# Plain fp32 in the down product of a table-weight FFN, ternary weights by column half, and a new order of calls

## The diff under test

The down product of the first FFN is done in plain fp32: looked-up weights are copied whole from PSUM to `fd` by ScalarE and the gated values are written whole to `fh` by VectorE, so that `f_high`, `f_low` and the three low parts of the down weights are gone, and each product has one term in place of three. A semaphore of its own, `lk_down`, counts the finished down weights. Ternary pieces of the up projection hold one column half of gate and up for one half of the rows, in place of all of gate or all of up, and `t_up` waits for two pieces before tile 0 and for four before tile 4, where it waited for four before tile 0. The lists of calls of TensorE, VectorE, ScalarE and GpSimd are reordered; the list of TensorE is shown in whole where it differs, and of VectorE's the part around `p_norm(0, ...)`.

```diff
-        fd_hi = sb("fd_hi", [P, NF, D], F32R)
-        fd_lo = sb("fd_lo", [P, NF, D], F32R)
+        fd = sb("fd", [P, NF, D], F32)
...
-        fh_hi = sb("fh_hi", [P, NF, CH], F32R)
-        fh_lo = sb("fh_lo", [P, NF, CH], F32R)
+        fh = sb("fh", [P, NF, CH], F32)
...
-                    src = w_gu[q // 2 * P:(q // 2 + 1) * P, q % 2 * QC:(q % 2 + 1) * QC]
-                    dst = q_b[i][:]
+                    f, h = q % 2, q // 2
+                    src = w_gu[f * P:(f + 1) * P, :].rearrange("p (n c) -> p n c", n=2)[:, :, h * LC:(h + 1) * LC]
+                    dst = q_b[i][:].rearrange("p (n c) -> p n c", n=2)
...
-                s.activation(lookup_dst(l, fw_hi, fd_hi), lookup_bank(l), ACT.Copy)._wait_ge(mk_used, GROUPS * (l + 1)).then_inc(lk_hi, 1)
+                kind, c, f = LOOKUPS[l]
+                if kind == "D":
+                    s.activation(fd[:, 2 * c:2 * c + 2, :].rearrange("p m d -> p (m d)"), lookup_bank(l),
+                                 ACT.Copy)._wait_ge(mk_used, GROUPS * (l + 1)).then_inc(lk_down, 1)
+                else:
+                    s.activation(lookup_dst(l, fw_hi), lookup_bank(l), ACT.Copy)._wait_ge(mk_used, GROUPS * (l + 1)).then_inc(lk_hi, 1)
...
-                    act.wait_ge(f_lo[b], m - FR + 1)
+                    act.wait_ge(f_h[b], m - FR + 1)
                 s.activation(f_sh[b][m % FR][0:r, :], bank[F_BANK[b][m % 2]][0:r, 0:SEQ], ACT.Silu)._wait_ge(f_z[b], m + 1).then_inc(f_s[b], 1)
-
-            def f_high(m, b):
-                r = f_rows(m)
-                s.activation(fh_hi[0:r, m, seq(b)], f_sh[b][m % FR][0:r, :], ACT.Copy)._wait_ge(f_h[b], m + 1).then_inc(f_hi[b], 1)
...
-                    dst = tw[q // 2][:, q % 2 * QC:(q % 2 + 1) * QC]
+                    f, h = q % 2, q // 2
+                    dst = tw[f][:].rearrange("p (n c) -> p n c", n=2)[:, :, h * LC:(h + 1) * LC]
                 else:
                     m = (q - QGU) * QC // D
                     dst = td[:, m:m + QC // D, :].rearrange("p m d -> p (m d)")
-                s.activation(dst, q_c[q % 2][:], ACT.Copy)._wait_ge(q_add, q + 1).then_inc(q_out, 1)
+                src = q_c[q % 2][:].rearrange("p (n c) -> p n c", n=2) if q < QGU else q_c[q % 2][:]
+                s.activation(dst, src, ACT.Copy)._wait_ge(q_add, q + 1).then_inc(q_out, 1)
...
-                v.tensor_tensor(h, h, up, ALU.mult)._wait_ge(f_s[b], m + 1).then_inc(f_h[b], 1)
-
-            def f_low(m, b):
-                r = f_rows(m)
-                v.tensor_tensor(fh_lo[0:r, m, seq(b)], f_sh[b][m % FR][0:r, :], f32(fh_hi[0:r, m, seq(b)]),
-                                ALU.subtract)._wait_ge(f_hi[b], m + 1).then_inc(f_lo[b], 1)
+                v.tensor_tensor(fh[0:r, m, seq(b)], h, up, ALU.mult)._wait_ge(f_s[b], m + 1).then_inc(f_h[b], 1)
 
...
             def lookup(l, e):
                 w = lookup_width(l)
-                if e == 0 and l >= 2:
+                if e == 0 and l == NL - 1:
+                    pe.wait_ge(lk_down, 1)
+                elif e == 0 and l >= 2:
                     pe.wait_ge(lk_out, l - 1)
                 hit = mask[l % MR][:].bitcast(FP8).rearrange("p j (w e) -> p j w e", e=GROUPS)
...
             def f_down(m, b):
                 r = f_rows(m)
                 if m == 0:
-                    pe.wait_ge(lk_out, DOWN_DONE[0] if b == 0 else NL - 1)
+                    pe.wait_ge(lk_down, 1 if b == 0 else NF // 2 - 1)
                 elif b == 0 and m % 2 == 0:
-                    pe.wait_ge(lk_out, DOWN_DONE[m // 2])
+                    pe.wait_ge(lk_down, m // 2 + 1)
                 z = halves(bank[DOWN_BANK[b]])
-                last = products([(z[:, t, :], [(h[0:r, m, b * SEQ + t * P:b * SEQ + (t + 1) * P], w[0:r, m, :])
-                                             for h, w in ((fh_hi, fd_hi), (fh_hi, fd_lo), (fh_lo, fd_hi))])
-                                 for t in range(ST)], m == 0, m == NF - 1, f_lo[b], m + 1)
+                last = products([(z[:, t, :], [(fh[0:r, m, b * SEQ + t * P:b * SEQ + (t + 1) * P], fd[0:r, m, :])])
+                                 for t in range(ST)], m == 0, m == NF - 1, f_h[b], m + 1)
                 if m == NF - 1:
...
@@ -1292,7 +1260,7 @@
                 if t == 0:
                     pe.wait_ge(att_in, 16 * 4)
                 if t == 1:
-                    pe.wait_ge(lk_out, NL)
+                    pe.wait_ge(lk_down, NF // 2)
                 if t == 3:
...
 
             def t_up(m, b):
-                if (m, b) == (0, 0):
-                    pe.wait_ge(q_out, QGU)
+                if b == 0 and m % (NT // 2) == 0:
+                    pe.wait_ge(q_out, KT * (m // (NT // 2) + 1))
                 if m == 0:
                     pe.wait_ge(v_ok, b + 1)
...
-            ternary_sub(2)
-            ternary_add(2)
             add_to_x(2, 1)
+            s_recip(0)
             ln_stats(3, 2)
+            p_norm(0, 0)
+            p_norm(0, 1)
             ln_stats(3, 3)
             ln_mean(3, 2)
             ln_mean(3, 3)
-            s_recip(0)
-            p_norm(0, 0)
-            p_norm(0, 1)
             ln_var(3, 1)
             ln_shift(3, 1)
...
             first_lookup(1, 2)
             first_lookup(1, 3)
             lookup(1, 0)
+            lookup(1, 1)
             ln_turn(1, 0)
             ln_turn(1, 1)
-            lookup(1, 1)
             lookup(1, 2)
             gate(1, 0)
             gate(0, 0)
             lookup(1, 3)
             lookup(2, 0)
             lookup(2, 1)
-            ln_turn(1, 2)
             lookup(2, 2)
             lookup(2, 3)
-            ln_turn(1, 3)
             lookup(3, 0)
             lookup(3, 1)
             lookup(3, 2)
             lookup(3, 3)
             lookup(4, 0)
             lookup(4, 1)
+            lookup(4, 2)
+            lookup(4, 3)
+            ln_turn(1, 2)
+            ln_turn(1, 3)
             ternary_sum(0, 0)
             turn_back(0)
-            lookup(4, 2)
             gate(0, 1)
-            lookup(4, 3)
+            lookup(5, 0)
+            ternary_sum(0, 1)
+            lookup(5, 1)
             gate(1, 1)
-            lookup(5, 0)
-            lookup(5, 1)
-            ternary_sum(0, 1)
             lookup(5, 2)
             lookup(5, 3)
+            ternary_sum(1, 0)
+            lookup(6, 0)
+            lookup(6, 1)
             ln_turn(2, 0)
             ln_turn(2, 1)
-            lookup(6, 0)
-            lookup(6, 1)
             lookup(6, 2)
             lookup(6, 3)
+            ternary_sum(1, 1)
             f_up(0, 0)
             f_up(1, 0)
             lookup(7, 0)
             lookup(7, 1)
             lookup(7, 2)
             lookup(7, 3)
+            f_down(0, 0)
+            f_up(2, 0)
+            f_up(3, 0)
             lookup(8, 0)
             lookup(8, 1)
+            turn_back(1)
+            f_up(4, 0)
+            f_down(1, 0)
             lookup(8, 2)
             lookup(8, 3)
-            ternary_sum(1, 0)
-            turn_back(1)
-            f_up(2, 0)
-            f_up(3, 0)
-            f_up(4, 0)
-            f_down(0, 0)
-            f_down(1, 0)
+            f_down(2, 0)
             ln_turn(2, 2)
+            f_up(5, 0)
             ln_turn(2, 3)
-            f_up(5, 0)
-            f_down(2, 0)
             f_down(3, 0)
             f_down(4, 0)
+            ternary_sum(2, 0)
             f_up(0, 1)
+            f_up(1, 1)
+            ternary_sum(2, 1)
             f_down(5, 0)
-            f_up(1, 1)
-            ternary_sum(1, 1)
             f_down(0, 1)
             f_up(2, 1)
             f_up(3, 1)
+            f_up(4, 1)
             ln_turn(3, 0)
-            f_up(4, 1)
             ln_turn(3, 1)
-            ternary_sum(2, 0)
             f_down(1, 1)
             qk_product(0)
-            ternary_sum(2, 1)
             qk_product(1)
+            f_down(2, 1)
             f_up(5, 1)
-            f_down(2, 1)
             scores(0)
             f_down(3, 1)
             f_down(4, 1)
             f_down(5, 1)
             ternary_sum(3, 0)
             values(0)
+            ternary_sum(3, 1)
             weighted(0)
+            ternary_sum(4, 0)
             ln_turn(3, 2)
             ln_turn(3, 3)
-            ternary_sum(3, 1)
             attended(0)
             qk_product(2)
             qk_product(3)
-            ternary_sum(4, 0)
             values(1)
             scores(1)
             ln_turn(4, 0)
@@ -1492,21 +1460,21 @@
             t_up(7, 0)
             t_up(0, 1)
             t_up(1, 1)
-            t_sum(0)
             t_up(2, 1)
             t_up(3, 1)
+            t_sum(0)
             t_down(0, 1)
+            t_up(4, 1)
+            t_up(5, 1)
             t_down(4, 0)
             t_down(5, 0)
-            t_up(4, 1)
-            t_up(5, 1)
-            t_down(6, 0)
             t_up(6, 1)
             t_up(7, 1)
-            t_down(7, 0)
             t_down(1, 1)
             t_down(2, 1)
+            t_down(6, 0)
             t_down(3, 1)
```

(232 more changed lines are left out.)

70 lines of the change are left out of this document (28 added, 42 removed).

## The computation

```python
x = x + attn0(layernorm(x))    # gated linear recurrence
x = x + ffn0(layernorm(x))     # weights from a 16-entry table
x = x + attn1(layernorm(x))    # softmax over channels, head_dim 8
x = x + ffn1(layernorm(x))     # ternary weights, rms norm

def ffn0(x, lut, gate_idx, up_idx, down_idx):      # HIDDEN 256, INTER 688
    gate = einsum('bsh,oh->bso', x, lut[gate_idx])
    up = einsum('bsh,oh->bso', x, lut[up_idx])
    h = silu(gate) * up
    return einsum('bsh,oh->bso', h, lut[down_idx])

def ternary_quant(w, g=64):
    w = w.astype(bfloat16); w_g = w.reshape(-1, g)
    scale = clip(mean(abs(w_g), axis=-1, keepdims=True), 1e-08, None)
    w_hat = (clip(round(w_g / scale), -1, 1) * scale).reshape(w.shape)
    return w + stop_gradient(w_hat - w)

def ffn1(x, w_gate_up, w_proj):                     # H = 1024
    gate, up = split(einsum('bsd,hd->bsh', x, ternary_quant(w_gate_up)), 2, axis=-1)
    hn = rms_norm(silu(gate) * up)
    return einsum('bsh,dh->bsd', hn, ternary_quant(w_proj))
```

## The kernel as it stood

| | |
|---|---|
| time, median of 3 runs | 125.17 us (124.59 to 125.24) |
| profiled execution, own time | 124.33 us |
| its span, first to last instruction | 122.5 us (cores 122.0 to 122.5) |
| granted TensorE clock | 1.00 on all cores (one 0.999) |
| TensorE busy | 115.3 us (94%) |
| VectorE busy | 100.0 us (82%) |
| ScalarE busy | 81.9 us (67%) |
| GpSimd busy | 29.3 us (24%) |

### Its profile

The page is one execution under the profiler, slowest core; times in us unless marked ns, Lnnn a source line. Parts: engine busy times, 40 slices in busy tenths (PEclk is TensorE's granted clock), DMA queues, the critical chain, the costliest instruction groups (busy, mean ns, idle before and its releaser), DMA issues.

```text
span 122.5 us, 2850 instructions; the slowest of 8 cores (122.0 to 122.5 us)
## 1 busy us (share of the span) xinstructions
PE 115.3 (94%) x1055; PEld 87.5 (71%) x1055; DVE 100.0 (82%) x257; ACT 81.9 (67%) x165; POOL 29.3 (24%) x55
## 2 busy tenths in 40 slices
PE   3998998999999999999999998999969999999991
PEld 1354543554567579999994886756668999999990
DVE  2599989998789769699699998199589999778663
ACT  4103699967899755713499679733899969668820
POOL 6508930002000002001200103103200275427730
PEclk9999999999999999999999999999999999999999
DMA  3796097980000000000600501600070000000022
GB/s 34 161 273 185 13 130 198 254 171 25 3 0 5 0 0 5 0 0 0 83 11 0 82 4 15 73 0 0 0 91 0 0 0 0 0 3 5 0 83 88
DMA packets 5437, 6.11 MB, mean 50 GB/s; under 512 B 560, under 2 KB 4144, under 8 KB 5424
## 3 DMA queue, kind: packets, MB, share of 16 engines
q1 hardware_dynamic: 3792, 4.36, 13.8%
q0 software_dynamic: 1632, 1.57, 10.0%
HBM read 6.98 MB, written 0.52 MB: 61 GB/s over the span
## 4 chain that ended last, share of the span: by engine, by line
PE 82%; DVE 6%; DMA 4%; ACT 2%; issue 1%; SPq 1%
PE bank L1185 58%; PE bank L1234 16%; DMA xr<-L_attn_x 4%; PE bank L1202 3%; PE bank L1287 2%; PE bank L1366 1%; DVE mask L821 1%; DVE xr L923 1%; PE bank L1253 1%; ACT g_ta L458 1%; SPq L284 1%; DVE n_lo L790 1%; DVE xr L761 1%; DVE power L797 1%; DVE ln_st L766 1%
## 5 line engine op out<-in xcount | busy, mean ns | idle before, releaser
L1234 PE MATMUL bank<-mask,table 128*32 128x512 fp8e4 (+1 forms) x384 | 22.6, 376 | 0.5 <-DVE mask L821 0.5
L385 POOL TENSOR_TENSOR ln_rs<-ln_ve,minus_half 128x2 f32<-128x2 f32 x8 | 7.5, 938 | 46.1 <-DVE ln_ve L776 46.0
L1185 PE MATMUL bank<-n_hi,tw 128*128 128x256 f32 x64 | 16.6, 296 | 1.2 <-DVE n_lo L790 1.2
L1234 PEld LDWEIGHTS bank<-mask,table 128*32 128x32 bf16 x384 | 10.0, 94 | 10.4 <-issue 2.1
L1185 PE MATMUL bank<-n_lo,tw 128*128 128x256 f32 x64 | 15.7, 282 | 0.0
L1185 PEld LDWEIGHTS bank<-n_hi,tw 128*128 128x128 f32 x64 | 12.2, 190 | 2.0 <-DVE n_lo L790 1.8
L390 POOL TENSOR_TENSOR t_acc<-t_acc,t_sq 128x256 f32<-128x256 f32 x12 | 9.9, 822 | 15.2 <-ACT t_sq L533 14.4
L1185 PE MATMUL bank<-n_hi,fw_hi 128*128 128x256 f32 x44 | 13.3, 302 | 0.0
L1185 PE MATMUL bank<-n_hi,fw_lo 128*128 128x256 f32 x44 | 12.4, 282 | 0.0
L1185 PE MATMUL bank<-n_lo,fw_hi 128*128 128x256 f32 x44 | 12.4, 282 | 0.0
L1185 PEld LDWEIGHTS bank<-n_lo,tw 128*128 128x128 f32 x64 | 12.2, 191 | 0.1
(11 more groups left out here) (140 smaller groups left out, 307.5 us busy)
## 6 DMA issues: line engine op xcount, KB each, us to landing
q_b<-w_gu POOLq DMA_DIRECT2D x4, 256.0 KB, 5.9
idx<-gu_idx SPq DMA_DIRECT2D x3, 256.0 KB, 6.0
idx<-dn_idx SPq DMA_DIRECT2D x3, 256.0 KB, 6.5
xr<-L_attn_x SPq DMA_DIRECT2D x2, 256.0 KB, 5.8
q_b<-w_pr POOLq DMA_DIRECT2D x2, 256.0 KB, 4.6
out<-xr SPq DMA_DIRECT2D x4, 128.0 KB, 1.7
idx<-gr_idx SPq DMA_DIRECT2D x2, 192.0 KB, 3.5
idx<-first_idx SPq DMA_DIRECT2D x2, 128.0 KB, 3.7
```

The lines of the kernel that those rows point to most:

```text
L385: g.tensor_tensor(rs[k][:, tiles(b)], ve[k][:, tiles(b)], minus_half[:], ALU.pow)._wait_ge(ln_ve[k], b + 1).then_inc(ln_rs[k], 1)
L1185: ins = mm(place, l, r, start=first and begins, stop=last and i == len(terms) - 1, skip_group_check=True)
L1234: last = mm(lookup_bank(l)[j * QUAD:(j + 1) * QUAD, :], table[:, e, k, :], hit[:, j, 0:w, e], start=(e, k) == (0, 0), stop=(e, k) == (GROU ...
```

## A guess before measuring

TensorE, busy 94% of the span, was taken to bound the kernel. Product +1.7, first norm's transposes -0.8, p_n wait -0.5 and last third -0.2 made +0.2 us on 125.17: 125.4 us predicted, range 124.1 to 126.6.

## On the chip

The edit cost 0.77% of the run time.

The changed kernel takes 125.65 us (median) against 125.09 us, in 12 executions of each. The ratio is 1.0077, interval 1.0045 to 1.0108: slower by 0.8%, or 1.0 us. The profiled execution took 125.5 us, its span is 124.0 us and the granted clock is 0.998 to 1.0.

The account below looks back on a forecast made before the run.

Parts of the forecast that it names:

- the likeliest case: Whole kernel: time within 0.5% of the kernel before, chance 0.38; slower by over 0.5% had 0.35, faster 0.27.
- the cost of the product: Down product on TensorE: plain fp32 0.43 us per product against 0.36 us for three terms, +1.7 us for 24.
- a small gain at the end: Last third of the kernel: its new order gives about -0.2 us.
- Mean durations would have misled: Down product's records on TensorE: mean durations would suggest a gain, but records overlap their neighbours.
- The relief of the other engines: VectorE loses 4.1 us of fh_lo and more, ScalarE as many fh_hi copies; by itself this buys TensorE little.
- The closed gaps: New order on TensorE: first norm's second-half transposes about -0.8 us, wait for p_n about -0.5 us.
- The wait for n_lo: TensorE's 1.2 us wait follows from a copy and a subtraction in series and stays.
- slow-side worry: Transposes of the second norm's second half stand closer behind turn_back and could wait about 1 us.

## Afterwards

### Why the forecast held, and where its sum was off

The forecast was 125.4 us, 0.2 us slower, within a range of 124.1 to 126.6; the kernel came out 0.8% (interval 0.45% to 1.1%) slower, 125.65 against 125.09 us. So the range held, but the likeliest case was a difference within 0.5%, and that was not met. The sum missed about 0.8 us: the cost of the product was right, what the new order costs in the middle was left out, and a small gain at the end did not come. In what follows, "middle" is the stretch on TensorE from the first up product of the first FFN to the first value product of the attention; "early" runs from the second piece of lookups to the middle, "late" from the middle to the first up product of the second FFN.

**The main cause is the down product on TensorE.** The forecast read from starts that plain fp32 costs 0.43 us per product against 3 x 0.12 us for the split, and got +1.7 us for 24. With this part of the change alone in the old order, the middle grew from 38.41 to 40.16 us, +1.75 us, no other stretch moved by over 0.04 us, and the kernel took 126.37 us against 125.13 (ratio 1.0094, 1.0058 to 1.0131). With the change complete but three fp32r terms per product on TensorE (all of the same rounded values, so without the work for the parts) the middle was 1.60 us shorter than in the changed kernel and the kernel 1.25 us faster, 124.51 us against 124.67 before. Both point the same way, with 1.2 us in the times and 1.6 to 1.75 us in the traces; the interval of the first run's times (0.7 to 1.6 us) ends just below its trace, and that difference is open. The Trainium skill, "FP8 and Floating Point Precision", section "TensorE Precision Notes", counts four passes through the array for true fp32; the trace agrees as far as it can show it, since a product takes 3.6 times the 0.12 us between two fp32r starts, where the split needs three; it shows two records for each plain fp32 product, and not the passes themselves.

**Mean durations would have misled, as the forecast said.** The durations of the product's records add up to 20.9 us before and 18.7 us after (48 of 389 ns), while from start to start it went up by 1.75 us. The time that the records cover together rose too, from 10.6 to 12.4 us.

**The relief of the other engines bought nothing by itself.** The forecast said that hardly a wait of TensorE ends in the work for the parts, and this held. In the old order, with all the work for the parts gone, TensorE waited for the same tiles as long: 0.44 us for p_n, the attention's normalised weights, and 1.20 us for n_lo, the low part of the transposed norm that the second FFN starts on. But a condition was missed: in the new order the relief is needed. With the split's calls put back into the new order, the kernel took 131.93 us, and TensorE waited 5.2 us for the low parts; those calls were placed by hand, so this is one such order and not the best.

**The closed gaps were sized about right, one by one.** The forecast gave 0.8 us for the transposes of the first norm's second half and 0.5 us for the wait for p_n. Early, the kernel won 0.41 us, though two group sums of the ternary weights (together 0.39 us from start to start there) were moved into this stretch, so 0.8 us like for like; the wait of 0.56 us for xn, the values to be transposed, is gone. Late, it won 0.71 us, wait for p_n included. The wait for n_lo stayed at 1.20 us, as said. The 0.2 us of the last third did not come: from the first up product of the second FFN to the last start 29.89 us before, 29.93 after.

**The missed term is what the new order costs in the middle.** The forecast had no term for it. With the same plain fp32 product, the middle takes 40.16 us in the old order and 40.51 us in the new, +0.35 us, though two group sums (0.2 to 0.3 us each) left it: about 0.8 us more for the same matmuls. Of this, 0.24 us is in the lookups: the last 96 took 43.99 - 38.45 = 5.54 us in one stretch and take 2.84 + 1.47 + 1.47 = 5.78 us in three. Doing the last piece in one stretch again took 0.17 us off the middle, 125.79 us against 125.13. If the other cut cost the same, the two make 0.34 us, an estimate from that run; the rest, about 0.5 us, was not isolated. It is no wait that the traces show: on core 7 TensorE has no idle time in the middle in either order, though a stop shorter than the overlap of two records would not show. Nor do kinds of matmul change more often in all: the middle is 27 stretches of one kind in the new order and 28 in the old. What differs is which kinds meet: the lookups stand in three stretches in place of one, and the down product in eight in place of seven. No run shows that as the cause. Another 0.13 us passes between the landing of x and the early stretch: VectorE has one small call more there before the mask that TensorE waits for.

The sum of the traces: product +1.75, order in the middle +0.35, early -0.41, late -0.71, start and end +0.17, together +1.15 us, against +0.96 us timed. The forecast's slow-side worry, a wait of about 1 us of the second norm's transposes, did not come true: they show no wait. The ternary pieces by column half play no part either; with whole columns in the new order every stretch kept its length to 0.04 us, and the second FFN's up product waited 1.20 us for n_lo in both.

What the order is worth remains the least sure number. With plain fp32 the traces give 0.40 + 0.71 - 0.35 - 0.12 = 0.6 us (early, late, middle, start) and the times 0.2 us (1.0077 against 1.0094). With three terms the early, late and middle stretches give 0.40 + 0.38 - 0.50 = 0.3 us, since part of the late gain turns into a wait for xn; the start takes 0.1 us of it back, and the times give 0.3 us (0.9977, interval 0.9943 to 1.0012). Within the intervals of the times it may also be nothing.

### What to carry to other kernels

On a TensorE that starts matmul after matmul, price a change of number format from start to start in the stretch where it acts, not by adding up rows or mean durations of records that overlap: here plain fp32 products replaced three fp32r terms each, the durations of the records fell from 20.9 to 18.7 us, and the change cost 1.75 us. The engine's own busy time, in which overlaps count once, rose by 1.7 us and was no trap. Work taken from engines for which nobody waits (calls of 11.8 us here) gives nothing back until a wait ends in it, though a later order may come to need it. When calls are reordered, count for each stretch both the waits that close and the cuts that the new order makes in stretches of one kind of matmul.

### What the runs showed of the hardware

- From the last lookup's start to the next matmul of another kind 0.32 us pass, which looks like a cost of changing. Most of it is the usual distance: lookups start in groups of four, and the next group follows after 0.21 to 0.23 us. Making 48 lookups one stretch in place of two saved 0.10 us in them and 0.17 us in all.
- A plain fp32 product of 128x256 takes 0.43 us from start to start and three fp32r terms 0.36 us, at a granted clock of 0.998 to 1.0. For 24 products that came to 1.75 us in one order and 1.60 us in the other.
